# An attention and mixture-of-experts layer on one core: the token table made by products of comparisons, the attention lists reordered, the head masks made later

**Profile.** One profiled execution on the slowest core, in us unless ns is written; L12 is line 12 of the kernel. 1 busy time (PEld: TensorE's weight loads), 2 busy tenths in 40 slices (PEclk: granted clock), 3 DMA queues, 4 the chain that ended last, 5 costly groups with the idle time before them and its releaser, 6 DMA issues.

```text
span 1084.2 us, 29521 instructions
## 1 busy us (share of the span) xinstructions
PE 913.6 (84%) x10046; PEld 798.7 (74%) x10047; DVE 604.6 (56%) x1084; ACT 627.0 (58%) x1442; POOL 366.3 (34%) x437
## 2 busy tenths in 40 slices
PE   2787887878888768883299999999999999999992
PEld 2676676767677647762189898989898988988872
DVE  4799999999888747442232323232323233324564
ACT  2888888898787726432345454555555555544440
POOL 6143333424343126776131111121212121105775
PEclk9999999999999859986699999999999999999996
DMA  2233434342221134767231111111111111104665
GB/s 87 86 110 111 133 102 136 106 132 75 65 78 59 50 117 83 123 100 91 83 106 53 49 48 48 48 48 48 48 48 48 48 48 49 40 31 125 202 205 160
DMA packets 82886, 92.98 MB, mean 86 GB/s; under 512 B 18617, under 2 KB 70978, under 8 KB 82818
## 3 DMA queue, kind: packets, MB, share of 16 engines
q1 hardware_dynamic: 72162, 72.31, 24.3%
q0 software_dynamic: 8864, 18.66, 6.5%
q10 hardware_dynamic: 1792, 1.09, 0.4%
HBM read 62.88 MB, written 29.14 MB: 85 GB/s over the span
## 4 chain that ended last, share of the span: by engine, by line
PE 42%; DMA 9%; POOL 4%; DVE 3%; issue 3%; SPq 2%; ACT 0%; DVEq 0%; POOLq 0%
PE ps L90 13%; PE ps L91 13%; PE ps L92 13%; DMA b_sb<-in_w 5%; POOL yg L963 4%; PE ps L1230 2%; DMA x_dram<-og 1%; DVE og L1109 1%; DMA yg<-ydisp,pos_all 1%; DMA og<-x_dram 1%; SPq L817 1%; ACT w_h L1002 0%; DVE og L1148 0%; SPq L853 0%; DVE og L1117 0%
## 5 line engine op out<-in xcount | busy, mean ns | idle before, releaser
L988 ACT ACTIVATE a<-ps,b_sb 128x256 f32<-128x256 f32 x312 | 130.5, 470 | 174.2 <-PE ps L92 174.2
L952 POOL DMA_INDIRECT xb<-xrow,tokg x78 | 76.9, 986 | 348.8 <-PE ps L1230 162.7
L1136 DVE TENSOR_TENSOR a_l<-a,a_h 128x2048 f16<-128x2048 f32 x55 | 126.2, 2295 | 107.8 <-ACT a_h L998 107.6
L90 PE MATMUL ps<-xbt_h,w_h 128*128 128x256 f16 x624 | 170.2, 273 | 1.6 <-DVE xbt_l L1187 1.6
L92 PE MATMUL ps<-w_h,a_l 128*128 x624 | 170.2, 273 | 0.0
L92 PE MATMUL ps<-xbt_h,w_l 128*128 128x256 f16 x624 | 170.2, 273 | 0.0
L91 PE MATMUL ps<-xbt_l,w_h 128*128 128x256 f16 x624 | 170.2, 273 | 0.0
L91 PE MATMUL ps<-w_l,a_h 128*128 x624 | 170.2, 273 | 0.0
L90 PE MATMUL ps<-w_h,a_h 128*128 x624 | 170.2, 273 | 0.0
L400 ACT ACTIVATE w_h<-ps,mx 128x128 f32<-128x128 f32 x512 | 143.9, 395 | 17.5 <-DVE mx L481 16.6
L1187 DVE TENSOR_TENSOR xbt_l<-ps,xbt_h 128x512 f16<-128x512 f32 x39 | 26.9, 691 | 202.6 <-ACT xbt_h L994 202.6
(11 more groups left out here) (204 smaller groups left out, 2475.1 us busy)
## 6 DMA issues: line engine op xcount, KB each, us to landing
ydisp<-og SPq DMA_DIRECT2D x39, 256.0 KB, 2.1
stage<-in_w SPq DMA_DIRECT2D x16, 512.0 KB, 3.9
b_sb<-in_w SPq DMA_DIRECT2D x16, 512.0 KB, 7.7
og<-x_dram SPq DMA_DIRECT2D x48, 128.0 KB
xs<-in_x SPq DMA_DIRECT2D x32, 128.0 KB, 2.0
cs<-in_ctx SPq DMA_DIRECT2D x32, 128.0 KB, 2.1
xr<-in_x SPq DMA_DIRECT2D x32, 128.0 KB, 2.3
x_dram<-x SPq DMA_DIRECT2D x32, 128.0 KB, 2.0
```

The lines of the kernel that those rows point to most:

```text
L90: eng.matmul(out, stationary[0], moving[0], start=start, stop=False)
L988: ins = act.activation(a32[:, f * R:(f + 1) * R], h_ps(f), ACT.Silu, scale=1 / WSCALE, bias=b1_sb[:, bass.ds(own_e * FB + f, 1)] if is_exp ...
L1136: dve.tensor_tensor(a[par][1][:], a32[:], a[par][0][:], ALU.subtract).then_inc(a_ready, 1)
```

**Timings so far.**

| what | value |
|---|---|
| time of three runs, median (lowest to highest) | 1088.76 us (1087.52 to 1092.64) |
| profiled execution, its time / its span | 1085.98 us / 1084.2 us |
| busy over the span: TensorE, VectorE, ScalarE, GpSimd | 913.6, 604.6, 627.0, 366.3 us |
| mean granted TensorE clock | 0.936 |
| attention, about 15 to 400 us: distance of one step's first maxima to the next, late steps without weights | 10.88 us (305.97 to 316.85) |
| there: idle of VectorE ahead of the first maxima, until the scores are there | 1.19 to 1.26 us |
| choice and placing, end of it on VectorE (first `a_l` of the front blocks) | 413.41 us |
| 600 to 700 us, expert blocks: TensorE busy, clock | 100.00 of 100 us, 1.00 |
| head masks on GpSimd at the start | 3.87 to 12.24 us |
| first normalized tile (`xn`) on GpSimd, after them | 14.19 us; the mean and variance it needs ended at 8.96 us |
| first masked keys (`km_h`) on ScalarE | 21.49 us |

**Task.**

```python
# x, ctx: (32, 128, 256) f32
x = x + tanh(g_xattn) * cross_attention(layernorm(x), ctx, ctx)   # 16 heads of 16
h = layernorm(x)                                   # T = 4096 tokens of 256
probs = softmax(h @ Wg)                            # 8 experts
vals, idx = top_k(probs, 2)
weights = vals / (sum(vals) + 1e-9)
y = silu(h @ W1[e] + b1[e]) @ W2[e] + b2[e]        # F = 1024, for the two experts of a token
shared = silu(h @ Ws1 + bs1) @ Ws2 + bs2           # for every token
x = x + tanh(g_ffn) * (sum of weights * y + 0.1 * shared)
```

**Modification.** The table no longer goes through DRAM. For each of the 64 columns of token choices VectorE compares the row's lane (its place modulo 128) with 0 to 127, GpSimd compares the slot (its place divided by 128) with 0 to 77 and multiplies by the token number, and TensorE sums the 64 products of the two in PSUM; VectorE turns the sum into `tok_all`. From there GpSimd copies two columns for each expert block. Indirect scatter, padding, the read-back and the null row are gone; `place` now also works out the first block of each expert and the final positions, and `ydisp` is stored with another order of rows. In attention, VectorE divides by the sums at the end of a step and not behind the first two maxima of the next, and takes the low parts of `acts` earlier; TensorE's list has both projections ahead of most of the `attend` products; ScalarE copies `acts` before the third group's exponentials. The head masks are made behind the first normalized tile.

```diff
+            pool.wait_ge(const_self, 12)
             pool.engine_nop().then_inc(const_ready, 1)
...
+            def head_masks():
+                for i in range(2):
+                    for g in range(GRP):
...
+                        pool.affine_select(out=col, in_=col, compare_op=ALU.is_gt, fill=1.0, base=lo,
+                                           pattern=[[0, 1]], channel_multiplier=-1).then_inc(const_self, 1)
...
+                pool.wait_ge(const_self, 12 + 4 * GRP)
+                pool.engine_nop().then_inc(masks_ready, 1)
...
+                if isinstance(t, int) and t == FIRST + 1:
+                    head_masks()
...
-                if live(t, NB):
-                    expo(t, par, 2)
-                    turned(t, 1)
                 b = t + 2
                 if live(b, NB):
                     act.wait_ge(acts_mm, b + 1)
                     wait(act, v_mm, b - 1)
                     act.activation(acts[par][0][:], turn_ps, ACT.Copy).then_inc(acts_hi, 1)
+                if live(t, NB):
+                    expo(t, par, 2)
+                    turned(t, 1)
...
                     act.wait_ge(qk_mm, b + 1)
                     wait(act, s_mm, GRP * (b - 1))
                     act.activation(q[par][0][:], qk_ps[:, 0:KB, :], ACT.Copy, scale=QSCALE)
+                    if isinstance(t, int) and t == FIRST + 1:
+                        act.wait_ge(masks_ready, 1)
                     for i in range(2):
                         ins = act.activation(km[par][0][:, :, i, :], qk_ps[:, KB:2 * KB, :], ACT.Copy,
                                              scale=headmask[:, i:i + 1])
...
                     maxima(t, par, 0)
+                if live(t, NB):
                     maxima(t, par, 1)
-                b = t - 1
-                if live(b, NB):
-                    dve.wait_ge(av_mm, GRP * b + GRP)
-                    dve.reciprocal(rec[:], av_ps[:, :, DH]).then_inc(norm_self, 1)
-                    dve.wait_ge(norm_self, b + 1)
-                    wait(dve, ot_mm, b)
-                    dve.tensor_tensor(on[:].rearrange("p (h w) -> p h w", h=NH), av_ps[:, :, 0:DH],
-                                      rec[:].unsqueeze(2).to_broadcast([P, NH, DH]), ALU.mult).then_inc(on_ready, 1)
                 b = t - 2
                 if live(b, NB):
                     dve.wait_ge(oproj_mm, b + 1)
...
+                b = t - 4
+                if live(b, NB):
+                    dve.wait_ge(lr_mm, b + 1)
+                    dve.tensor_scalar(v["logits"][:, bass.ds(b, 1), :].rearrange("p n e -> p (n e)"), logit_ps,
+                                      1 / WSCALE, None, ALU.mult).then_inc(lr_ready, 1)
...
                     ins.then_inc(qk_ready, 1)
                 if live(t, NB):
                     maxima(t, par, 2)
+                if live(t, NB):
+                    maxima(t, par, 3)
+                b = t + 2
+                if live(b, NB):
+                    dve.wait_ge(acts_hi, b + 1)
+                    dve.tensor_tensor(acts[par][1][:], turn_ps, acts[par][0][:], ALU.subtract).then_inc(acts_ready, 1)
+                if live(t, NB):
+                    turned(t, 0)
+                b = t - 1
+                if live(b, NB):
+                    dve.wait_ge(ot_hi, b + 1)
+                    dve.tensor_tensor(ot[1][:], ot_ps, ot[0][:], ALU.subtract).then_inc(ot_ready, 1)
                 b = t - 2
                 if live(b, NB):
                     dve.wait_ge(x2_ready, b + 1)
                     dve.bn_stats(st2[par][:], x2[par][:]).then_inc(ln2_self, 1)
-                if live(t, NB):
-                    maxima(t, par, 3)
-                if live(b, NB):
                     wait_apart(dve, spare, ln2_self, b + 1)
                     dve.bn_aggr(mv2[par][:], st2[par][:]).then_inc(ln2_stats, 1)
...
+                if live(t, NB):
+                    turned(t, 1)
...
                     dve.bn_stats(st1[o][:], xs[o][:]).then_inc(ln1_self, 1)
...
                     wait_apart(dve, spare, ln1_self, b + 1)
                     dve.bn_aggr(mv1[o][:], st1[o][:]).then_inc(ln1_stats, 1)
-                b = t + 2
-                if live(b, NB):
-                    dve.wait_ge(acts_hi, b + 1)
-                    dve.tensor_tensor(acts[par][1][:], turn_ps, acts[par][0][:], ALU.subtract).then_inc(acts_ready, 1)
                 if live(t, NB):
                     turned(t, 2)
+                if live(t, NB):
+                    turned(t, 3)
                 b = t - 3
                 if live(b, NB):
                     dve.wait_ge(xnt_hi, b + 1)
                     dve.tensor_tensor(xnt[o][:, 1], xnt_ps, xnt[o][:, 0], ALU.subtract).then_inc(xnt_ready, 1)
-                if live(t, NB):
-                    turned(t, 3)
                 b = t + 1
                 if live(b, NB):
...
                     dve.scalar_tensor_tensor(out=chunk_to(b, o, 1), in0=stage[o][:], scalar=WSCALE,
                                              in1=chunk_to(b, o, 0), op0=ALU.mult, op1=ALU.subtract)\
                        .then_inc(w_split[o], 1)
+                if live(t, NB):
+                    dve.wait_ge(av_mm, GRP * t + GRP)
+                    dve.reciprocal(rec[:], av_ps[:, :, DH]).then_inc(norm_self, 1)
+                    wait_apart(dve, spare, norm_self, t + 1)
+                    wait(dve, ot_mm, t)
+                    dve.tensor_tensor(on[:].rearrange("p (h w) -> p h w", h=NH), av_ps[:, :, 0:DH],
+                                      rec[:].unsqueeze(2).to_broadcast([P, NH, DH]), ALU.mult).then_inc(on_ready, 1)
...
                     for k in range(KB):
                         three(pe, v_ps, parts(acts[o], KB + k), parts(wa, WV, k), k == 0, False)
                     pe.matmul(v_ps, ones[:], bias[:, WV, :], start=False, stop=True).then_inc(v_mm, 1)
-                if live(t, NB):
+                b = t + 2
+                if live(b, NB):
+                    pe.wait_ge(acts_ready, b + 1)
+                    project(b, par, 0, WQ)
+                if live(t, NB):
+                    turn(t, 2)
                     attend(t, 0, par)
-                    turn(t, 2)
                 b = t - 3
                 if live(b, NB):
                     pe.wait_ge(xn2_ready, b + 1)
                         ins = pe.transpose(xnt_ps[:, k, :], xn2[o][:, k * P:(k + 1) * P], ident[:])
                     ins.then_inc(xnt_mm, 1)
                 if live(t, NB):
-                    attend(t, 1, par)
-                if live(t, NB):
                     turn(t, 3)
                 b = t + 2
                 if live(b, NB):
-                    pe.wait_ge(acts_ready, b + 1)
-                    project(b, par, 0, WQ)
-                if live(t, NB):
+                    project(b, par, KB, WK).then_inc(qk_mm, 1)
+                if live(t, NB):
+                    attend(t, 1, par)
                     attend(t, 2, par)
-                b = t + 2
-                if live(b, NB):
-                    project(b, par, KB, WK).then_inc(qk_mm, 1)
-                if live(t, NB):
                     attend(t, 3, par)
...
+        on_lane = [yg[1][:, 2 * i:2 * i + 2, :].rearrange("p k d -> p (k d)").bitcast(F16).rearrange("p (n c) -> p n c", n=BATCH)
+                   for i in range(2)]
+        on_slot = [yg[0][:, 1:4, :].rearrange("p k d -> p (k d)").bitcast(F16)[:, i * BATCH * SLOTS:(i + 1) * BATCH * SLOTS]
+                   .rearrange("p (n c) -> p n c", n=BATCH) for i in range(2)]
+        tok_f = yg[0][:, 1, 0:SLOTS]
...
+        token_ps = ps[:, 7, 0:SLOTS]
...
-                if isinstance(j, int) and j == NFRONT - 1:
-                    sp.wait_ge(table_ready, 1)
-                    sp.wait_ge(padded, 16 * (E + 1))
-                    for i in range(2):
-                        sp.wait_ge(listed[i], 16 * TOPK * NB // 2)
-                    tokens(sp, NFRONT, 0)
-                    tokens(sp, NFRONT + 1, 1)
...
-                if isinstance(j, int) and j == 4:
-                    sp.wait_ge(pool_const, 6)
-                    sp.dma_start(v["xrow"][T:, :], nullrow[:]).then_inc(null_stored, 16)
-                    sp.dma_start(v["tdisp"][E * REGION:, :].rearrange("(p i) o -> p (i o)", i=GB),
-                                 nulltok[:]).then_inc(padded, 16)
-                    sp.wait_ge(pad_ready, 1)
-                    for e in range(E):
-                        row = sp.value_load(padi[0:1, e:e + 1], min_val=0, max_val=E * REGION - R)
-                        sp.dma_start(v["tdisp"][bass.ds(row, R), :].rearrange("(p i) o -> p (i o)", i=GB),
-                                     nulltok[:]).then_inc(padded, 16)
...
-                b = j + 3
-                if isinstance(b, int) and b < NFRONT + 2:
-                    pass
-                elif is_expert(b):
-                    sp.wait_ge(xb_loaded[o], 16 * GB * half(b - NFRONT, o))
-                    tokens(sp, b, o)
...
                     sp.wait_ge(y_used, b + 1)
```

(170 more changed lines are left out.)

24 lines of the change are left out of this document (3 added, 21 removed).

**After the run.** The kernel now needs 1.7% less time.

The kernel after takes 1070.44 us (median of 4 runs, 1069.44 to 1071.97) against 1090.05 us for the kernel before (median of 4, 1087.52 to 1092.64): ratio 0.9827, 95% interval 0.9802 to 0.9851. The medians are 19.6 us apart.

What follows compares the result with a forecast made beforehand. The prediction took data movement, with weight loads slowed by 64 tiny scatters, to set the front blocks' pace. It summed 1088.8 - 25 + 2.5 - 5 - 2 to about 1059 us, between 1042 and 1074 us.

Steps and rivals of the forecast that it cites:

- Front blocks (-25): Eight front blocks, end of placing to 543.65 us: without scatter, padding stores and read-back, blocks take 12.5 to 13 us; 25 us off.
- the comparisons fit into idle time of their engines: Token table: the comparisons and 64 small products were to fit into idle engine time, with no us set for them.
- seven blocks of 12.5 to 13 us: Front blocks after the first: load, split, sum and issue as a ring, about 90 us in place of 116.
- Placing (+2.5): Placing, ahead of the first front block: eight short adds and the slot arithmetic cost about 2.5 us.
- Attention (-5): Attention, VectorE busy 224.9 of 240 us: reordering wins only part of the 15 us it is idle, 5 us.
- the path back to the scores keeps its members: Attention: the path from first maxima through ScalarE's list back to the scores was to keep its members; no separate size.
- Start (-2): Start of the kernel, where the masks still hold the first masked keys: 2 us off.
- After the front blocks (0): Expert blocks and back blocks, after the front blocks: the prediction's sum has no term for them.
- The way to the other side: Front blocks and attention: loads stay slow, only 18 us go, lists add 0.8 us per attention step; near 1096 us, slower 0.03.

**Why the prediction was right and where it was wrong.**

The forecast was 1059 us, with 1042 to 1074 as its range; the kernel takes 1070.4 us. The main cause of the gain is the one named: the 64 scatters of four-byte numbers are gone, and with them the slow weight loads of the front blocks. The loads land in 4.3 us where they took 8.2, and ScalarE waits 3.6 us for them in place of 65.8. When the scatter alone was added to a kernel that doesn't need it, with the comparisons on VectorE, the loads took 16.9 us in place of 4.6 and the kernel 41.1 us more.

Point by point, in us of the profiled spans (the forecast's steps in brackets):

- **Front blocks (-25): -23.1.** The term is nearly met by luck: two errors stand against each other. The first step that failed is that the comparisons fit into idle time of their engines. TensorE waits 33.7 us for GpSimd's comparisons, in two stretches of 20 us for 16 of them. With them on VectorE the front blocks, from placing to the seventh block's sum, took 91.2 us and not 107.1, and the whole kernel 1055.1 us. No row of the kernel before had a price for this instruction, and the forecast took none. The second is a count: the forecast set seven blocks of 12.5 to 13 us, about 90 us, against 116 us, but those 115.8 us, from the first block's sum to the seventh's, are six blocks. Six at 12.5 to 13 us take 75 to 78 us, and the term would have been about -39. That is what the end of the table in DRAM brought: with the comparisons on VectorE the six blocks took 73.2 us and all front blocks 39.0 us less than before (130.2 to 91.2). So the pace of a block was sized well; the term was 14 us too small by the count, and the comparisons on GpSimd, put at nothing, took 15.9 us back.
- **Placing (+2.5): +2.6.** Right, within the 0.3 us by which its end can be told.
- **Attention (-5): +4.7.** This is the largest miss, 9.7 us. Putting the old lists back, with all else as after, brought the end of the choice forward from 406.4 to 401.7 us. The step that failed is the overlap: the forecast counted part of VectorE's 15 us of idle time as won and put no cost beside it. But the new order lengthens the steps with weights: 11.3 us at full clock against 10.9, and a step of 12.6 us at a lowered clock every second time where it was 11.7 us every fourth time. About half of the 0.85 us that an average step lost is the longer step at full clock (0.4 us), and half the more frequent fall of the clock. In eleven such steps ScalarE waited 18.4 us for the first maxima, and 1.4 us over the same 130 us with the old lists. The late steps won, 10.1 to 10.6 against 10.9 us, but they are only the last eleven: the first twenty lost 14.8 us and these won 8.5. With VectorE's division alone put back the choice ended at 413.1 us, so the moved division is a gain; which other part of the lists costs was not isolated. The remark that the path back to the scores keeps its members was no ground for a gain at all.
- **Start (-2): -3.3.** With the old lists and the masks moved the choice ended 3.3 us before its time in the kernel before, in steps of the same lengths. Masked keys came at 17.93 us and not at 21.49. GpSimd makes the masks, from 11.29 to 17.63 us, faster than in the kernel before, since VectorE leaves it alone for most of that time.
- **After the front blocks (0): +3.1.** Not foreseen: 1.6 us in the 39 expert blocks and 1.5 us in the back blocks. No run isolates it.

The sum of the measured terms is -23.1 + 2.6 + 4.7 - 3.3 + 3.1 = -16.0 us; the forecast's was -29.5. Attention makes 9.7 of the 13.5 us between them. By the medians of the timed runs the gain is 19.6 us, 3.6 us more than these two traces show.

The way to the other side, slow loads without the scatter and 0.8 us on each attention step, came true in its second half for the steps with weights only (11.95 against 11.1 us), and not in its first.

**What to carry to other kernels.**

The price of many tiny indirect writes is not the time of the engine that issues them but what they do to everyone else's loads: look at the share of DMA time beside the GB/s, and at the landing time of an unrelated load while they run. A pace in us a block is worth only as much as the count of blocks that it is multiplied by: take both from the same two marks of the trace. Work moved to an engine that looks idle has to be priced by the instruction and beside what VectorE does at that time, and a wait in the list of an in-order engine makes everything behind it wait too. A reordering that shortens steps in one phase can lengthen them in another; count the steps of each, and read the clock of single steps before taking the difference for a longer path.

**What the runs showed of the hardware.**

- A GpSimd `tensor_scalar` of 128x78 elements takes 0.62 us undisturbed and up to 4.7 us beside VectorE instructions with two SBUF inputs. The head masks show it too: 128x1 selections take 0.18 us, and 1.07 to 1.13 us while VectorE splits the attention weights (11.15 to 13.51 us).
- 64 indirect DMAs of 128 four-byte elements, issued over about 100 us, raised the landing time of 512 KB loads from 4.6 to 16.9 us (415 to 510 us), with 0.75 of the DMA engines' time taken for 92 GB/s. Their own packets took 1.5% of that time; the packets of the other queue took 65.8% for 7.40 MB, and 39.5% for 12.06 MB without them. The Trainium skill, DMA: Bandwidth & Descriptors, section "Specifications", says that transfers under 512 B are done by read-modify-write; no run here shows what happens inside an engine, and why the other packets take longer beside them stays open.
- TensorE's granted clock fell from 1.00 to 0.50 (2.4 to 1.2 GHz) for about 3.5 us from 168.5 us on, in a step where TensorE had been idle for 2.07 us and had taken up work again at 167.70 us. In the kernel before the same fall came in every fourth step, in the kernel after in every second one, and in its late steps, 10.1 to 10.6 us long, not at all (1.00 from 268 to 378 us). Each such step is 0.8 to 1.3 us longer than its neighbours. What in the lists changes this pattern was not isolated; with the division alone put back it stayed at every second step with weights, and came in every third or so of the late ones.
